# GpSimd takes the gated values and six of nine residual additions; row statistics run one chunk later

## The chip, the cores and the metric

The kernel runs on one core of a Trainium2 chip. The metric is the device time of one execution in microseconds (us). The kernel before takes 293.72 us (median of three runs, 292.77 to 294.92). Engines are called as in the profile: PE (TensorE), DVE (VectorE), ACT (ScalarE), POOL (GpSimd), SP (SyncE, which only issues DMAs here).

## The reference, cut to what matters

Four sequences of 512 tokens and 256 features pass through a block of two parts.

```
x = x + xattn(layernorm(x), ctx, ctx)        # 8 heads of 32, gated linear attention (mLSTM)
x = x + moe(layernorm(x))                    # 32 experts, top 1, capacity 80

head:  D = exp(log_D - rowmax(log_D)),  log_D[i,j] = cs[i] - cs[j] + ig[j]  (j <= i)
       C = (q k^T / sqrt(32)) * D
       h = C / (max(|sum C|, exp(-max log_D)) + 1e-6) @ v
       h = h * rsqrt(mean(h^2) + 1e-6)
moe:   top1 = argmax(softmax(x w_router)); slot = top1*80 + running count of earlier tokens
       y = (silu(x w_gate) * (x w_up)) w_down, times the router's probability; dropped over 80
```

All arithmetic is in float32, but for the one-hot counts.

## The kernel before, in words

Each sequence is cut into CH = 4 chunks of 128 tokens, so there are NT = 16 chunks. Stage one (0 to 36 us) normalizes x, transposes x and ctx and computes the gates. Stage two is the **chunk loop** (36 to 151 us): 16 steps s, one chunk a step. Stage three is its **tail** (151 to 183 us): the last chunks' rows, the last routing and the scatter of all tokens into expert order. Stage four is the **expert loop** (183 to 293 us), 32 experts.

Everything is written by hand in fixed order on each engine, with semaphores between engines. A step does the following, where "pair u" is the two chunks 2u and 2u+1 (pairs 0 to 6; the last two chunks are units 7 and 8 of one chunk each; PAIRS = 7).

- SP (`broadcast_m`) sends a row of maxima to all partitions of one of five `decay` buffers. It may do so when `outputs` of the chunk five earlier is done (`own_done`).
- POOL (`mask_m`, L392) masks that buffer three steps ahead of its use, ACT (`decay_of`, L522) takes the exponentials, one step ahead.
- PE (`scores`, L693) multiplies queries and keys, DVE (`decay_scores`, L1014) multiplies the scores by the decays. PE (`outputs`, L713 and L724) forms the chunk's outputs: the carried part from `state`, and the chunk's own part.
- **Gated values.** `scaled_values` (L1070) multiplies the chunk's values `ve` by a gate of `tok` and gives `vp`. PE (`state_sum`, L738) multiplies ctx by `vp` into `pstate`, and DVE (`update_state`, L1083, L1088, L1093) adds that to the state. Only chunks 0 to 2 of a sequence need it: 12 in all.
- DVE (`combine`, L1028 and L1032 or L1035) adds the two parts of the outputs into `hs`.
- For each pair, DVE (`normalizer`, L1043 to L1052) forms the argument of a power, POOL (`head_scale`, L416) raises it to -1/2 and DVE (`residual`) multiplies `hs` by it (L1103), adds `hs` to the rows `rowsX` (**the residual addition**, L1107) and takes mean and variance of each row (**the row statistics**, L1111, L1114, L1117). POOL (`row_scale`, L424) gives the row's inverse deviation, DVE (`norm_coefs`, L1123 and L1124) two coefficients, and from these ACT normalizes the rows, PE transposes and multiplies them for the router (five steps behind).
- Every four chunks DVE chooses experts and slots (`choose`, `gate_of`, `place`), and POOL (`scatter_rows`, L408) writes 4 chunks of rows to DRAM, with 4 indirect DMAs.

The order that PE follows in a step matters here: scores, then `state_sum`, then the router, then `outputs` of the chunk before:

```
                if s >= 1:
                    scores(s)
                if s % CH < CH - 1:
                    state_sum(s)
                if s >= LAG + 1:
                    ...
                    router(s - LAG - 1)
                if s >= 1:
                    outputs(s - 1)
```

In the tail, DVE finishes units 7 and 8, whose `residual` waits for `head_scale`. On POOL these come behind the two groups of scatters of steps 14 and 15.

Of the kernel before, what the change touches and what calls it, by code (L numbers as in the profile page):

```python
# [24 lines left out]
ALU = mybir.AluOpType  # L25
# [7 lines left out]
P = 128  # L33
# [5 lines left out]
def build(nc, x, ctx_in, ik, ib, fk, fb, w_router, w_gate, w_up, w_down, consts, out):  # L39
    B, S, D = x.shape  # L40
    NH = ik.shape[1]
    HD = D // NH
    H1 = HD + 1
    CH = S // P
    NT = B * CH
# [8 lines left out]
    HB = B // 2  # L54
    HN = NT // 2
# [15 lines left out]
    with ExitStack() as stack:  # L71
# [12 lines left out]
        rowsX = sb("rowsX", [P, NT, ROW])  # L84
# [144 lines left out]


        PAIRS = NT // 2 - 1

        def first(u):

# [12 lines left out]
        def rows_of(u):  # L247
            return slice(first(u), first(u) + chunks_of(u))

        def sums_of(u):  # L250

            return slice(first(u) % 4, first(u) % 4 + chunks_of(u))

        def n_state(n):

            return (n // CH) * (CH - 1) + min(n % CH + 1, CH - 1)
# [114 lines left out]
        def _(pool):  # L371
# [29 lines left out]
            def scatter_rows(b):  # L401

                pool.wait_ge(slot_ready, b + 1)
                if b == 0:
                    pool.wait_ge(init_out, 16)
                    pool.wait_ge(idset, 1)
                for n in range(b * CH, (b + 1) * CH):
                    nc.gpsimd.indirect_dma_start(  # L408
                        out=xbuf, out_offset=bass.IndirectOffsetOnAxis(ap=slot[:, n:n + 1], axis=0),
                        in_=rowsX[:, n, :], in_offset=None, bounds_check=SLOTS - 1,  # L410
                        oob_is_err=False).then_inc(rows_out, 16)
# [8 lines left out]
            def row_scale(u):  # L420

                pool.wait_ge(var_ready, u + 1)
                v = rowsX[:, rows_of(u), D + 1]
                nc.gpsimd.tensor_tensor(v, v, neghalf[:, 0:chunks_of(u)], ALU.pow).then_inc(rstd_ready, 1)  # L424

            for s in range(NT):
                if s + 3 < NT:
                    mask_m(s + 3)
                elif s >= NT - 2:

                    scatter_rows(s - NT + 2)
                if s % 2 == 0 and s >= 2:
                    head_scale((s - 2) // 2)
                if s % 2 == 1 and s >= 3:
                    row_scale((s - 3) // 2)
            for u in (PAIRS, PAIRS + 1):
                head_scale(u)
            for u in (PAIRS, PAIRS + 1):
# [3 lines left out]
            for e in range(E + 2):  # L442
# [6 lines left out]
                d = e - 2  # L449
# [420 lines left out]
        def _(dve):  # L870
# [189 lines left out]
                ins.then_inc(route_step, 1)  # L1060
                dve.wait_ge(route_step, links[0])

            def scaled_values(n):

                b, c = divmod(n, CH)
                dve.wait_ge(ve_ready, n + 1)
                if n_state(n) > 2:
                    dve.wait_ge(state_done, n_state(n) - 2)
                w = tok[:, b // HB, c, b % HB * NH:(b % HB + 1) * NH].unsqueeze(2).broadcast_to([P, NH, H1])
                V.tensor_tensor(vp[:, n_state(n) % 2],  # L1070
                                        ve[:, n % 4, 0:NH * H1].rearrange("p (h d) -> p h d", h=NH), w,
                                        ALU.mult).then_inc(vp_ready, 1)

            def update_state(n):
                k = n_state(n)
                b, c = divmod(n, CH)
# [21 lines left out]
            def residual(u):  # L1098

                dve.wait_ge(r_ready, u + 1)  # L1100
                hv = hs[:, sums_of(u)].rearrange("p c h d -> p (c h) d")[:, :, 0:HD]
                rs = small[:, 4 + u % 2, halves(u)].rearrange("p c h -> p (c h)")
                V.tensor_tensor(hv, hv, rs.unsqueeze(2).broadcast_to([P, NH * chunks_of(u), HD]),  # L1103
                                ALU.mult).then_inc(scaled_ready, 1)
                dve.wait_ge(scaled_ready, u + 1)
                x3 = rowsX[:, rows_of(u), 0:D].rearrange("p c (h d) -> p c h d", h=NH)
                V.tensor_tensor(x3, x3, hs[:, sums_of(u), :, 0:HD], ALU.add).then_inc(norm_step, 1)  # L1107
                dve.wait_ge(norm_step, u + 1)
                ns = range(first(u), first(u) + chunks_of(u))
                for n in ns:  # L1110
                    last = V.bn_stats(st2[:, n % 2, :], rowsX[:, n, 0:D])  # L1111
                link(last)
                for n in ns:
                    last = V.bn_aggr(rowsX[:, n, D:D + 2], st2[:, n % 2, :])  # L1114
                link(last)
                v = rowsX[:, rows_of(u), D + 1]
                V.tensor_scalar(v, v, LN_EPS, None, ALU.add).then_inc(var_ready, 1)  # L1117

            def norm_coefs(u):

                dve.wait_ge(rstd_ready, u + 1)
                mean, rstd = (rowsX[:, rows_of(u), D + i] for i in range(2))
                V.tensor_scalar(bcoef[:, rows_of(u), 0], rstd, 1.0, None, ALU.add)  # L1123
                V.scalar_tensor_tensor(out=bcoef[:, rows_of(u), 1], in0=mean, scalar=-1.0, in1=rstd,  # L1124
                                       op0=ALU.mult, op1=ALU.mult).then_inc(coef_ready, 1)
# [41 lines left out]
                    link(V.tensor_tensor(hotsum[:], hotsum[:], hotpart[:], ALU.add))  # L1167

            dve.wait_ge(cstb_set, 3)
            scaled_values(0)  # L1170
            for s in range(NT):
                if s > CHOSEN and (s - CHOSEN - 1) % CH == 0:
                    gate_of((s - CHOSEN - 1) // CH)
                    place((s - CHOSEN - 1) // CH)
                decay_scores(s)
                if s + 1 == HN:
                    dve.wait_ge(tok_ready, 2)
                    dve.wait_ge(chdec_ready, 2)
                if s + 1 < NT and (s + 1) % CH < CH - 1:
                    scaled_values(s + 1)  # L1180
                if s >= CHOSEN and (s - CHOSEN) % CH == 0:
                    choose((s - CHOSEN) // CH)
                if s % CH < CH - 1:
                    update_state(s)
                if s >= 1:
                    combine(s - 1)
                if s % 2 == 0 and s >= 2:
                    normalizer((s - 2) // 2)
                if s % 2 == 0 and s >= 4:
                    norm_coefs((s - 4) // 2)  # L1190
                if s == NT - 1:
                    normalizer(PAIRS)
                if s % 2 == 1 and s >= 3:
                    residual((s - 3) // 2)

                if s == 0:
                    add_bias(1)
                if s == 1:
                    sum_log_forget(1)
                if s == 2:  # L1200
                    running_max(1)
                    exp_arguments(1)
                if s == 3:
                    select_decays(1)
                if s == 4:
                    copy_decays(1)
# [2 lines left out]
            normalizer(PAIRS + 1)  # L1209
            norm_coefs(PAIRS - 1)  # L1210
            residual(PAIRS)
            residual(PAIRS + 1)
            norm_coefs(PAIRS)
            norm_coefs(PAIRS + 1)
            choose(B - 2)
# [102 lines left out]
```

## Time and profile before

| what | us |
|---|---|
| median of three runs | 293.72 (292.77 to 294.92) |
| the profiled execution | 294.69 |
| its span, first to last instruction | 292.9 |
| DVE busy in the span | 173.3 |
| POOL busy in the span | 125.4 |

A span's views give times from the span's first instruction. The profiled execution took 1.8 us more than its span, and 1.0 us more than the median of the runs. Busy time of DVE is unevenly spread: in 40 equal slices of the span it is at 80% or more in ten in a row, the 14th to the 23rd.

### The profile page before, as it was taken

How to read it: one execution, taken by the hardware profiler on the slowest of the kernel's cores; microseconds unless marked ns; L12 is line 12 of the kernel's file. 1: busy time of each engine (PE TensorE's matmuls, PEld its weight loads, DVE VectorE, ACT ScalarE, POOL GpSimd, SP SyncE). 2: the span in 40 equal slices, each digit the busy share in tenths (PEclk: the TensorE clock that was granted, in tenths of full speed). 3: DMA queues.
4: the chain of work that ended last, by engine and by line, in shares of the span. 5: the costliest groups of instructions: out<-in, count | busy, mean ns of one | idle time of the engine just before them, and what ended most of it. 6: DMA issues, size and time to landing. Idle time of an engine off the chain costs nothing.

```text
span 292.9 us, 4932 instructions
## 1 busy us (share of the span) xinstructions
PE 233.9 (80%) x1540; PEld 197.1 (67%) x1540; DVE 173.3 (59%) x497; ACT 105.4 (36%) x285; POOL 125.4 (43%) x129
## 2 busy tenths in 40 slices
PE   1898859638029996799887649599999999999990
PEld 1897627435017765668746439499999999999980
DVE  3785663998307989999998860224444444444430
ACT  1347589253503867477733542000101010101010
POOL 6230060142015446252587545205555555656452
PEclk9999995987758998979979557759999999999997
DMA  7940393208997899923122024808596978991000
GB/s 206 345 126 4 121 353 110 103 15 243 268 248 226 285 308 285 319 81 115 47 91 93 1 90 141 182 0 265 158 373 188 379 228 314 334 383 51 20 25 17
DMA packets 37674, 52.30 MB, mean 179 GB/s; under 512 B 6387, under 2 KB 22266, under 8 KB 37648
## 3 DMA queue, kind: packets, MB, share of 16 engines
q1 hardware_dynamic: 35344, 47.86, 52.9%
q0 software_dynamic: 2304, 4.12, 4.2%
q8 instruction: 13, 0.21, 0.3%
q14 instruction: 13, 0.11, 0.1%
HBM read 40.92 MB, written 9.58 MB: 172 GB/s over the span
## 4 chain that ended last, share of the span: by engine, by line
PE 49%; DVE 20%; DMA 8%; POOL 6%; issue 6%; SPq 5%; ACT 3%; POOLq 1%; DVEq 0%; ACTq 0%
PE pq L841 22%; PE pq L849 9%; PE pq L693 5%; SPq L296 4%; POOL small L416 4%; DMA qm<-qkT 3%; PE pown L637 3%; PE pown L724 2%; DVE hs L1103 2%; POOL xbuf L408 2%; DVE st L1111 2%; DVE rowsX L1107 1%; DMA rowsX<-in_x_dram 1%; PE pq L678 1%; DMA decay<-mrows 1%
## 5 line engine op out<-in xcount | busy, mean ns | idle before, releaser
L841 PE MATMUL pq<-qkT,W 128*128 128x96 f32 x512 | 69.1, 291 | 0.0
L841 PEld LDWEIGHTS pq<-qkT,W 128*128 128x128 f32 x512 | 67.3, 207 | 0.1
L455 POOL DMA_INDIRECT out_dram<-qkT x32 | 29.2, 912 | 47.5 <-DVE qkT L1252 47.2
L693 PE MATMUL pq<-qm,qkT 128*128 128x512 f32 x64 | 39.0, 741 | 13.1 <-DMA qm<-qkT 13.1
L624 ACT ACTIVATE qkT<-pq 128x160 f32<-128x160 f32 x32 | 9.7, 303 | 96.0 <-PE pq L841 96.0
L392 POOL TENSOR_SCALAR_AFFINE_SELECT decay<-decay 128x1024 f32<-128x1024 f32 x16 | 17.8, 1110 | 52.4 <-DMA decay<-mrows 52.3
L522 ACT ACTIVATE decay<-decay,tok 128x128 f32<-128x128 f32 x128 | 39.0, 387 | 1.2 <-POOL decay L392 1.1
L1243 DVE TENSOR_TENSOR qkT<-pq,qkT 128x160 f32<-128x160 f32 x32 | 10.4, 324 | 48.2 <-ACT qkT L624 48.2
L724 PE MATMUL pown<-ve,decay 128*128 128x96 f32 x256 | 32.7, 284 | 1.2 <-DVE hs L1035 1.2
L849 PE MATMUL pq<-W,qkT 128*80 128x256 f32 x128 | 33.4, 385 | 0.0
L724 PEld LDWEIGHTS pown<-ve,decay 128*128 128x128 f32 x256 | 31.8, 202 | 1.4 <-issue 1.4
L416 POOL TENSOR_TENSOR small<-small,cst 128x16 f32<-128x16 f32 (+1 forms) x9 | 23.9, 2662 | 17.2 <-DVE small L1052 17.2
L693 PEld LDWEIGHTS pq<-qm,qkT 128*128 128x128 f32 x64 | 13.5, 234 | 24.3 <-DMA qm<-qkT 13.6
L1014 DVE SCALAR_TENSOR_TENSOR decay<-pq,decay 128x1024 f32<-128x1024 f32 x16 | 19.6, 1223 | 16.9 <-PE pq L693 14.4
L447 POOL TENSOR_TENSOR qkT<-qkT 80x256 f32<-80x256 f32 x32 | 23.6, 738 | 7.2 <-DVE qkT L1229 6.6
L849 PEld LDWEIGHTS pq<-W,qkT 128*80 128x80 f32 x128 | 17.4, 153 | 4.7 <-issue 0.3
L408 POOL DMA_INDIRECT xbuf<-rowsX,slot x16 | 16.4, 1025 | 9.6 <-DVE slot L1163 4.9
L1252 DVE SCALAR_TENSOR_TENSOR qkT<-pq,qkT 80x256 f32<-80x256 f32 x32 | 15.4, 480 | 7.4 <-PE pq L849 6.7
L1229 DVE TENSOR_SCALAR qkT<-qkT 80x256 f32<-80x256 f32 x32 | 12.8, 401 | 11.0 <-DMA qkT<-xbuf 11.0
L466 ACT COPY qkT<-pq 128x512 f32<-128x512 f32 x16 | 9.2, 583 | 17.7 <-PE pq L678 17.7
L738 PEld LDWEIGHTS pstate<-vp,ctxN 128*128 128x128 f32 x48 | 8.2, 217 | 10.0 <-issue 5.5
L547 ACT COPY xtT<-pmisc 128x256 f32<-128x256 f32 x12 | 4.5, 372 | 26.6 <-PE pmisc L771 26.6
(141 smaller groups left out, 364.9 us busy)
## 6 DMA issues: line engine op xcount, KB each, us to landing
decay<-mrows SPq DMA_DIRECT2D x16, 512.0 KB, 5.5
W<-in_L_ffn_w_gate_dram SPq DMA_DIRECT2D x32, 256.0 KB, 4.9
W<-in_L_ffn_w_up_dram SPq DMA_DIRECT2D x32, 256.0 KB, 5.1
W<-in_L_ffn_w_down_dram SPq DMA_DIRECT2D x32, 256.0 KB, 6.0
xbuf<-xinit SPq DMA_DIRECT2D x1, 2600.0 KB, 17.1
qkT<-xbuf SPq DMA_DIRECT2D x8, 325.0 KB, 3.7
qm<-qkT SPq DMA_DIRECT2D x64, 32.0 KB, 3.6
out_dram<-base SPq DMA_DIRECT2D x16, 128.0 KB, 2.6
```

The source lines that it names most:

```text
L392: nc.gpsimd.affine_select(out=v, in_=v, compare_op=ALU.is_ge, fill=NEG, base=0, pattern=[[0, NH], [1, P]], channel_multiplier=-1).then_inc ...
L408: nc.gpsimd.indirect_dma_start(out=xbuf, out_offset=bass.IndirectOffsetOnAxis(ap=slot[:, n:n + 1], axis=0), in_=rowsX[:, n, :], in_offset= ...
L416: nc.gpsimd.tensor_tensor(small[:, 4 + u % 2, halves(u)].rearrange("p c h -> p (c h)"), small[:, 2 + u % 2, halves(u)].rearrange("p c h -> ...
L447: nc.gpsimd.tensor_tensor(ebase[0:C, e % 4, :], erow[0:C, e % NR, 0:D], ext[0:C, e % 2, :], ALU.add).then_inc(e_base, 1)
L455: nc.gpsimd.indirect_dma_start(out=out_rows, out_offset=bass.IndirectOffsetOnAxis(ap=erow[0:C, d % NR, D + 3:D + 4].bitcast(U32), axis=0), ...
L522: last = nc.scalar.activation(v, v, ACT.Exp, bias=tok[:, f, c, r0 + h:r0 + h + 1])
L693: last = nc.tensor.matmul(pq[:, 2 * (n % 2) + g, :], kT[:, g, chunk(n)], qm[:, n % 2, g].rearrange("p h i -> p (h i)"), start=True, stop=True)
L724: last = nc.tensor.matmul(pown[:, h * H1:h * H1 + CW], decay[:, n % 5, h * P:(h + 1) * P], ve[:, n % 4, h * H1:h * H1 + CW], start=True, s ...
L841: last = nc.tensor.matmul(o_, w, extT[:, e % 2, g, :], start=(g == 0), stop=(g == G - 1))
L849: last = nc.tensor.matmul(pq[0:C, 2 + e % 2, 0:D], ehT[:, e % 2, j, :], W[:, e % NSLOT, 2, j, :], start=(j == 0), stop=(j == G - 1))
L1014: V.scalar_tensor_tensor(out=decay[:, n % 5, :], in0=pq[:, 2 * (n % 2):2 * (n % 2) + 2, :].rearrange("p g i -> p (g i)"), scalar=float(HD) ...
L1252: V.scalar_tensor_tensor(out=eout[0:C, e % 4, :], in0=pq[0:C, 2 + e % 2, 0:D], scalar=erow[0:C, e % NR, D + 2:D + 3], in1=ebase[0:C, e % 4 ...
```

## The change: what it does

`scaled_values` moves from DVE to POOL, all 12 of them. The residual addition of pairs 0 to 5 (`POOL_ADDS` = 6) moves from DVE to POOL as `add_residual`; pair 6 and units 7 and 8 keep it on DVE. The row statistics become a function of their own, `row_stats`: for pairs 0 to 5 it runs one step later than before, on DVE behind `decay_scores` of the next step. On POOL the order within a step is now: mask, `row_scale` (even steps, one step later than before), gated values, `head_scale` (even steps) or residual addition (odd steps), scatters.

```diff
@@ block.gpsimd
+        POOL_ADDS = PAIRS - 1
...
+            def scaled_values(n):
+                b, c = divmod(n, CH)
+                pool.wait_ge(ve_ready, n + 1)
+                pool.wait_ge(tok_ready, n // HN + 1)
+                if n_state(n) > 2:
+                    pool.wait_ge(state_done, n_state(n) - 2)
+                w = tok[:, b // HB, c, b % HB * NH:(b % HB + 1) * NH].unsqueeze(2).broadcast_to([P, NH, H1])
+                nc.gpsimd.tensor_tensor(vp[:, n_state(n) % 2],
+                                        ve[:, n % 4, 0:NH * H1].rearrange("p (h d) -> p h d", h=NH), w,
+                                        ALU.mult).then_inc(vp_ready, 1)
+            def add_residual(u):
+                pool.wait_ge(scaled_ready, u + 1)
+                x3 = rowsX[:, rows_of(u), 0:D].rearrange("p c (h d) -> p c h d", h=NH)
+                nc.gpsimd.tensor_tensor(x3, x3, hs[:, sums_of(u), :, 0:HD], ALU.add).then_inc(norm_step, 1)
+            scaled_values(0)
             for s in range(NT):
                 if s + 3 < NT:
                     mask_m(s + 3)
-                elif s >= NT - 2:
-                    scatter_rows(s - NT + 2)
+                if s % 2 == 0 and 4 <= s < POOL_ADDS * 2 + 4:
+                    row_scale((s - 4) // 2)
+                if s + 1 < NT and (s + 1) % CH < CH - 1:
+                    scaled_values(s + 1)
                 if s % 2 == 0 and s >= 2:
                     head_scale((s - 2) // 2)
-                if s % 2 == 1 and s >= 3:
-                    row_scale((s - 3) // 2)
+                if s % 2 == 1 and 3 <= s < POOL_ADDS * 2 + 3:
+                    add_residual((s - 3) // 2)
+                if s >= NT - 2:
+                    scatter_rows(s - NT + 2)
+            row_scale(PAIRS - 1)
@@ block.vector
-            def scaled_values(n): ...
@@ residual(u)
-                dve.wait_ge(scaled_ready, u + 1)
-                x3 = rowsX[:, rows_of(u), 0:D].rearrange("p c (h d) -> p c h d", h=NH)
-                V.tensor_tensor(x3, x3, hs[:, sums_of(u), :, 0:HD], ALU.add).then_inc(norm_step, 1)
+                if u >= POOL_ADDS:
+                    dve.wait_ge(scaled_ready, u + 1)
+                    x3 = rowsX[:, rows_of(u), 0:D].rearrange("p c (h d) -> p c h d", h=NH)
+                    V.tensor_tensor(x3, x3, hs[:, sums_of(u), :, 0:HD], ALU.add).then_inc(norm_step, 1)
+            def row_stats(u):
                 dve.wait_ge(norm_step, u + 1)
...
             dve.wait_ge(cstb_set, 3)
-            scaled_values(0)
             for s in range(NT):
...
-                if s + 1 < NT and (s + 1) % CH < CH - 1:
-                    scaled_values(s + 1)
+                if s % 2 == 0 and 4 <= s < POOL_ADDS * 2 + 4:
+                    row_stats((s - 4) // 2)
...
                 if s % 2 == 1 and s >= 3:
                     residual((s - 3) // 2)
+                if s == NT - 1:
+                    row_stats(PAIRS - 1)
```

The first place is POOL's queue from step 13 into the tail, before: `row_scale` of pair 5, the four scatters of step 14, `head_scale` of pair 6, the four scatters of step 15, then the powers of the last units.

```order
L424 TENSOR_TENSOR rowsX<-rowsX,cst 128x2 [waits var_ready]
L408 DMA xbuf<-rowsX,slot 2560x260 [waits idset,init_out,slot_ready]
L408 DMA xbuf<-rowsX,slot 2560x260 x3
L416 TENSOR_TENSOR small<-small,cst 128x16 [waits z_ready]
L408 DMA xbuf<-rowsX,slot 2560x260 [waits slot_ready]
L408 DMA xbuf<-rowsX,slot 2560x260 x3
L424 TENSOR_TENSOR rowsX<-rowsX,cst 128x2 [waits var_ready]
L416 TENSOR_TENSOR small<-small,cst 128x8 [waits z_ready] x2
```

The same stretch with the change (L417 is `head_scale`, L425 `row_scale`, L409 the scatter, L435 the gated values, L443 the residual addition):

```order
L435 TENSOR_TENSOR vp<-ve,tok 128x264 [waits state_done,tok_ready,ve_ready]
L443 TENSOR_TENSOR rowsX<-rowsX,hs 128x2x256 [waits scaled_ready]
L425 TENSOR_TENSOR rowsX<-rowsX,cst 128x2 [waits var_ready]
L417 TENSOR_TENSOR small<-small,cst 128x16 [waits z_ready]
L409 DMA xbuf<-rowsX,slot 2560x260 [waits idset,init_out,slot_ready]
L409 DMA xbuf<-rowsX,slot 2560x260 x3
L409 DMA xbuf<-rowsX,slot 2560x260 [waits slot_ready]
L409 DMA xbuf<-rowsX,slot 2560x260 x3
L425 TENSOR_TENSOR rowsX<-rowsX,cst 128x2 [waits var_ready]
L417 TENSOR_TENSOR small<-small,cst 128x8 [waits z_ready] x2
```

The first four scatters stood ahead of `head_scale` of pair 6 and now stand behind it; `row_scale` of pair 6 and the last two `head_scale` come behind all eight.

The second place is POOL's queue in steps 7 to 9 with the change; before, these steps held three masks, one L416 and one L424 only:

```order
L393 AFFINE_SELECT decay<-decay 128x1024 [waits mb_in0]
L435 TENSOR_TENSOR vp<-ve,tok 128x264 [waits state_done,tok_ready,ve_ready]
L443 TENSOR_TENSOR rowsX<-rowsX,hs 128x2x256 [waits scaled_ready]
L393 AFFINE_SELECT decay<-decay 128x1024 [waits mb_in1]
L425 TENSOR_TENSOR rowsX<-rowsX,cst 128x2 [waits var_ready]
L435 TENSOR_TENSOR vp<-ve,tok 128x264 [waits state_done,tok_ready,ve_ready]
L417 TENSOR_TENSOR small<-small,cst 128x16 [waits z_ready]
L393 AFFINE_SELECT decay<-decay 128x1024 [waits mb_in2]
```

Each gated-values product stands behind the mask of the chunk two further on, which waits for a DMA (`mb_in`), and in even steps also behind `row_scale`, which waits for DVE.

## Rows read from the trace of the kernel before

**Rows 1.** Windows by stage: length, busy time by engine, clock, DMA share, GB/s

```profile
36.00:62.50 26.50, 18.31 (x92) 13.48 (x91) 17.50 (x35) 18.79 (x52) 8.77 (x7) 0.87 0.50 166
...
85.90:151.00 65.10, 57.97 (x347) 42.73 (x348) 57.54 (x151) 40.99 (x125) 32.07 (x24) 0.89 0.65 205
151.00:182.70 31.70, 23.03 (x158) 19.64 (x157) 19.78 (x78) 12.04 (x30) 20.32 (x18) 0.71 0.24 83
```

**Rows 2.** The chain that ended last, tail: start, us, what

```profile
159.94 0.72 POOL rowsX L424
160.66 1.63 POOL small L416
162.31 0.44 DVE hs L1103
...
180.23 2.50 DMA xbuf<-rowsX,slot
```

**Rows 3.** DVE groups by form, 86 to 151 us: busy, mean ns, idle before

```profile
L1103 DVE TENSOR_TENSOR hs<-hs,small 128x512 f32<-128x512 f32 x5 | 5.2, 1034 | 0.7 <-POOL small L416 0.6
...
L1070 DVE TENSOR_TENSOR vp<-ve,tok 128x264 f32<-128x264 f32 x7 | 3.5, 503 | 0.0
L1107 DVE TENSOR_TENSOR rowsX<-rowsX,hs 128x512 f32<-128x512 f32 x5 | 3.5, 692 | 0.2
```

**Rows 4.** POOL groups by form, whole span

```profile
L447 POOL TENSOR_TENSOR qkT<-qkT 80x256 f32<-80x256 f32 x32 | 23.6, 738 | 7.2 <-DVE qkT L1229 6.6
L416 POOL TENSOR_TENSOR small<-small,cst 128x16 f32<-128x16 f32 x7 | 20.7, 2957 | 17.2 <-DVE small L1052 17.2
...
L408 POOL DMA_INDIRECT xbuf<-rowsX,slot x16 | 16.4, 1025 | 9.6 <-DVE slot L1163 4.9 <-issue 4.7
```

**Rows 5.** POOL in order of time, tail: start, us, line, what, idle before

```profile
145.75 1.18 POOL L408 DMA_INDIRECT xbuf<-rowsX,slot  x1 [0.59 <-issue]
...
150.94 2.93 POOL L416 TENSOR_TENSOR small<-small,cst 128x16 f32<-128x16 f32 x1 [0.17 <-DVE small L1052]
154.07 1.05 POOL L408 DMA_INDIRECT xbuf<-rowsX,slot  x1 [0.20 <-issue]
...
157.97 1.46 POOL L408 DMA_INDIRECT xbuf<-rowsX,slot  x1 [0.30 <-issue]
159.94 0.72 POOL L424 TENSOR_TENSOR rowsX<-rowsX,cst 128x2 f32<-128x2 f32 x1 [0.51 <-DVE rowsX L1117]
```

**Rows 6.** POOL in order of time, the loop's masks

```profile
39.77 1.09 POOL L392 TENSOR_SCALAR_AFFINE_SELECT decay<-decay 128x1024 f32<-128x1024 f32 x1 [0.54 <-DMA decay<-mrows]
...
86.50 1.09 POOL L392 TENSOR_SCALAR_AFFINE_SELECT decay<-decay 128x1024 f32<-128x1024 f32 x1 [13.32 <-DMA decay<-mrows]
...
104.20 1.09 POOL L392 TENSOR_SCALAR_AFFINE_SELECT decay<-decay 128x1024 f32<-128x1024 f32 x1
...
109.89 1.09 POOL L392 TENSOR_SCALAR_AFFINE_SELECT decay<-decay 128x1024 f32<-128x1024 f32 x1 [1.28 <-DMA decay<-mrows]
```

**Rows 7.** DVE in order of time, steps 5 to 9

```profile
89.74 1.23 DVE L1014 SCALAR_TENSOR_TENSOR decay<-pq,decay 128x1024 f32<-128x1024 f32 x1 [13.84 <-PE pq L693]
...
104.28 1.56 DVE L1103 TENSOR_TENSOR hs<-hs,small 128x512 f32<-128x512 f32 x1 [0.59 <-POOL small L416]
...
107.74 1.22 DVE L1014 SCALAR_TENSOR_TENSOR decay<-pq,decay 128x1024 f32<-128x1024 f32 x1
...
110.70 0.32 DVE L1043 SCALAR_TENSOR_TENSOR small<-hs 128x16 f32<-128x16 f32 x1
...
112.40 0.18 DVE L1052 SCALAR_TENSOR_TENSOR small<-small 128x16 f32<-128x16 f32 x1
...
115.11 0.42 DVE L1035 COPY hs<-pown 128x264 f32<-128x264 f32 x1
```

**Rows 8.** PE in order of time, steps 1, 8 and 9

```profile
43.49 1.22 PE L738 MATMUL pstate<-vp,ctxN 128*128 128x132 f32 x4 [2.72 <-DVE state L1083]
...
104.98 0.61 PE L738 MATMUL pstate<-vp,ctxN 128*128 128x132 f32 x4
...
106.33 1.92 PE L724 MATMUL pown<-ve,decay 128*128 128x96 f32 x16
...
110.02 0.61 PE L738 MATMUL pstate<-vp,ctxN 128*128 128x132 f32 x4
...
110.89 1.95 PE L724 MATMUL pown<-ve,decay 128*128 128x96 f32 x16
```

More of the change, by code:

```diff
@@ L1061, in link @@
                 dve.wait_ge(route_step, links[0])
[L1063 to L1072, printed above, removed]
             def update_state(n):
@@ L1188, in _ @@
                     normalizer((s - 2) // 2)
-                if s % 2 == 0 and s >= 4:
+                if s % 2 == 0 and 4 <= s < POOL_ADDS * 2 + 4:
                     norm_coefs((s - 4) // 2)
@@ L1211, in _ @@
             residual(PAIRS)
+            row_stats(PAIRS)
             residual(PAIRS + 1)
+            row_stats(PAIRS + 1)
             norm_coefs(PAIRS)
```

## The prediction

> **What bounds the kernel now.** I read the windows by stage first [rows 1]. In the chunk loop from 85.9 to 151 us DVE is busy 57.5 of 65.1 us, and 3.8 of the rest pass before its first instruction there at 89.74 [rows 7]: it works 94% of the time that follows. PE is busy 58.0, but that counts overlapping matmuls. POOL is busy 32.1 of 65.1. So in this stage the change moves work from the fullest engine to one that is half empty. In the tail, 151 to 182.7, DVE is busy 19.8 of 31.7, POOL 20.3: no engine is full, and what counts is the chain. The chain of waits [rows 2] runs there through POOL: L424 at 159.94, L416 behind it, and DVE's L1103 of unit 7 right after. It goes on to the last routing and the last scatter, whose DMA lands at 182.7. The expert loop begins only then and does not care how it came to that point, so each us that the tail's POOL chain moves is a us of the kernel.
>
> **What leaves DVE.** Seven products L1070 (503 ns) and five additions L1107 (692 ns) in the loop's full part: 3.5 + 3.5 = 7.0 us [rows 3], some 6 of it start to start, since DVE's instructions overlap by about 0.1. The statistics are as long as before, only later.
>
> **What POOL gets.** The trace has no such product or addition of 128 partitions on POOL. The nearest is the expert loop's L447: 738 ns for 256 columns [rows 4], 2.9 ns a column. By it a product of 264 columns takes 0.76 us and an addition of 512 columns 1.4, if part of the 738 is fixed cost, or 1.48 if none is. The lower bound is DVE's own: 0.42 and 0.69. I take 0.77 and 1.4: in the full part 7 x 0.77 + 5 x 1.4 = 12.4 us more, 44.5 of 65.1. POOL does not become full. What it becomes is late, because its queue is in order.
>
> **The loop, one pair worked through (steps 7 to 9).** POOL's power for pair 2 ends at 104.2 as before; a mask follows at 104.20, and beside it L1103 takes 1.56 us instead of some 0.69, so it ends at 105.85 [rows 6, 7]. DVE now goes straight to L1014 of step 8 at 105.9, which stood at 107.74: 1.8 us gained. But on POOL the gated values come behind that mask: 105.3 + 0.77 = 106.1. PE's L738 stood at 104.98, so it and L724 behind it move by 1.1, and L724 ends at 109.35 instead of 108.25 [rows 8]. POOL's addition ends at 107.5, DVE's statistics (1.15 us) at 108.65, state and carried part take DVE to 109.5, and the sum `hs` waits for PE until 109.4 and ends at 110.0. L1043 can start 0.7 earlier than its 110.70. There the next mask, landed at 109.89, holds it until 111.0, as the mask of 104.20 held L1103. The pair's last L1052 ends at 112.6, where it stood at 112.40 plus 0.18 [rows 7]. The pair gains nothing; without the mask's hold it would gain 0.7. In step 9 the product follows mask (111.0), `row_scale` (0.7) and its own 0.77: 112.5, against L738 at 110.02. L724 behind it ends at 115.3 instead of 112.8; DVE takes its result at 115.11 [rows 7, 8], so 2.3 us of slack are eaten and 0.2 lost. In later pairs some of the 0.7 shows. For the whole loop, up to the last L1052 of pair 6, I take a gain of 0.3 us. Bounds: 6 us, all that leaves DVE; and a loss of 7 x 1.1 = 7.7 us, if each of the seven products were as late as in step 8 and nothing absorbed it.
>
> The trace shows this hold only for masks against DVE's instructions. The Trainium skill (GPSIMD Engine Reference, Key points) says more: GpSimd shares its SBUF interfaces with VectorE and contends with VectorE instructions that have two SBUF inputs. By that rule the 12.4 us of new products and additions hold DVE too, as the masks do; the trace cannot confirm it, as no DVE instruction with two SBUF inputs is beside an L447. It is a rival below.
>
> **The first steps.** The first product went at once on DVE. On POOL it follows the third mask, 39.77 + 1.09 [rows 6], and ends at 41.7. PE's first L738 and the scores of step 1 wait for it; they fall into the 2.7 us that PE was idle before 43.49 [rows 8]. The granted clock averages 0.87 of 2.4 GHz there [rows 1], so PE is partly at its lower level of 1.2 GHz. They cost 0.5 + 1.9 us at the higher level, up to twice that at the lower, so PE reaches the second L738 at 44.1 to 46.5 instead of 43.49. It has then been busy longer and should be back at the higher level sooner. What hangs on it, through DVE's gate sums, is a DMA chain that ends at 85.9. I take +0.3; ends 0 and +1.5.
>
> The row scale of pair 0 now waits behind the mask at 86.50, with it DVE's coefficients, until 88.4. DVE had nothing to do until 89.74 [rows 6, 7]. This costs nothing as long as that DMA does not land 1.3 us later.
>
> **The tail.** Before, the four scatters of step 14 started at 145.75, while POOL would have waited for pair 6's normalizer, until 150.94 [rows 5]. They cost nothing there. Now they stand behind `head_scale` of pair 6. That one waits for the same normalizer, so POOL idles until 150.6 and then has, in a row: the power (2.93), eight scatters instead of four, then L424 of pair 6 and the two last L416. A scatter takes 1.03 us and 0.3 of issue [rows 4, 5]; the four from 154.07 to 159.43 took 5.4. Four more: 5.1 to 5.4. So POOL reaches L424 at 159.43 + 5.1 = 164.5, less the loop's gain. L424 stood at 159.94, after 0.51 us of waiting for DVE's variance, which is long there now. The shift is 159.43 + 5.1 - 159.94 = 4.6; with the quickest spacing seen in these rows it is 4.1. I take 4.4. L416 of unit 7 and L1103 behind it move by the same.
>
> **Sum.** 4.4 (tail) + 0.3 (first steps) - 0.3 (loop) = +4.4 us. The profiled execution took 294.69 us, so its like would take 299.1. It was 1.0 above the median of the runs, 293.72, and against that I forecast **298.1 us**, 1.5% slower. With the loop between a gain of 2 and a loss of 2 the forecast's own range is 296 to 300.
>
> **Rivals.**
> - *Freed DVE passes through.* If DVE's fullness alone sets the loop's length, all 6 us are gained: 293.72 + 4.7 - 6 = 292.4, no slower. For it: DVE is 94% busy. Against it: L1103 waits for POOL [rows 7], L738 now comes behind masks that wait for DMAs, and the 1.8 us gained at step 8 are gone at step 9. It decides once the loop gains over 4.7 us. Chance 0.12.
> - *Half of it.* A gain of 3 us, if the mask's holds fall otherwise: 293.72 + 4.7 - 3 = 295.4. Chance 0.15.
> - *Late products and holds.* POOL's products hold PE each step, and its additions hold DVE's two-input instructions, by the rule above. At half of the lower bound the loop loses 3.9: 293.72 + 4.7 + 3.9 = 302.3. For it: the mask at 109.89 shows how a product gets 2.5 us late. Against it: PE has slack of that size in step 9. Chance 0.15.
> - *The scatters are hidden after all.* If DVE's chain to unit 7 were late by itself, or four scatters issued back to back were much quicker, the move would cost nothing and the time be 293.7. Against it: POOL's row at 159.94 is on the chain and waited only 0.51. Chance 0.08.
>
> The forecast itself has 0.50. This kernel's measurements can tell 1%, 2.9 us, from no change. Slower by more than that: the forecast (nearly all of it) and the late products, 0.64. Faster by more than 1% needs a gain of over 7.6 us in the loop, more than leaves DVE, so only what I have misread gives it: 0.06. Within 1%: 0.30. The range that leaves out 2 in 10 is 293.2 to 301.8.
>
> **What the new profile would show.** (1) Tail: POOL idle ahead of pair 6's `head_scale`, eight scatters in a row after it, and its `row_scale` at 164 to 165. (2) The last L1052 of pair 6 (now L1076) at 150.3 to 151. (3) PE's `state_sum` released by POOL's products, at 106 and 112.5. (4) POOL's products at 0.77 and additions at 1.4 us. (5) L1014 of step 5 at 89.7 to 90.5. The prediction fails if the loop ends 2 us or more sooner or later than 150.6, most likely through the length of POOL's additions or through holds on DVE, or if L1103 of unit 7 is released by something other than POOL.

## The result: 1.8% slower

The changed kernel takes 298.84 us (median of 10 runs, 296.43 to 302.76), the kernel before in the same comparison 293.51 us (10 runs, 291.22 to 294.92). The ratio is 1.0181, with a 95% interval of 1.0135 to 1.0227: 5.3 us slower. Forecast were 298.1 us and a range of 293.2 to 301.8. The profiled execution of the changed kernel has a span of 297.9 us, 5.0 more than before. Medians here and below are over all runs of a kernel, while a ratio is taken over those within 1.5% of its fastest, so the two can differ; the profiles of three experiments (scatters in front, the first run of scatters behind, products early) are of executions above that mark, late mainly at their start.

The windows by stage of the changed kernel (length, busy time and count of PE, PEld, DVE, ACT, POOL, then PE's granted clock, DMA share, GB/s):

```profile
36.00:62.50 26.50, 18.28 (x97) 13.04 (x94) 14.72 (x32) 19.22 (x52) 10.67 (x10) 0.87 0.53 175
...
85.90:151.00 65.10, 55.38 (x347) 41.28 (x346) 52.25 (x138) 41.64 (x126) 40.03 (x33) 0.95 0.60 191
151.00:187.00 36.00, 22.71 (x151) 18.88 (x150) 20.38 (x82) 12.04 (x30) 24.41 (x22) 0.68 0.24 81
```

In the chunk loop DVE is relieved as meant, from 57.5 us busy to 52.3, and POOL has 40.0 instead of 32.1 [rows 1]. The stage is no shorter for it. The tail holds most of the loss: in the two profiles the changed kernel is 0.9 us ahead where step 5 begins, loses 1.5 from there to the end of the loop, and 4.6 in the tail. POOL in order of time there:

```profile
146.28 0.71 POOL L425 TENSOR_TENSOR rowsX<-rowsX,cst 128x2 f32<-128x2 f32 x1 [1.93 <-DVE rowsX L1134]
151.56 2.90 POOL L417 TENSOR_TENSOR small<-small,cst 128x16 f32<-128x16 f32 x1 [4.58 <-DVE small L1076]
154.65 1.20 POOL L409 DMA_INDIRECT xbuf<-rowsX,slot  x1 [0.19 <-issue]
...
164.30 0.97 POOL L409 DMA_INDIRECT xbuf<-rowsX,slot  x1 [0.30 <-issue]
165.29 0.75 POOL L425 TENSOR_TENSOR rowsX<-rowsX,cst 128x2 f32<-128x2 f32 x1
166.00 3.24 POOL L417 TENSOR_TENSOR small<-small,cst 128x8 f32<-128x8 f32 x2
```

POOL idles 4.6 us in front of `head_scale` of pair 6 (L417 at 151.56), and then issues eight scatters in a row. `row_scale` of pair 6 starts at 165.29, where it started at 159.94 [rows 5], and has waited for nothing but its own queue. Of these 5.35 us, 0.62 come from the loop's end (151.56 against 150.94) and 4.7 from the queue. The chain of waits passes through the same place:

```profile
164.30 0.97 POOL xbuf L409
165.29 0.75 POOL rowsX L425
166.04 1.62 POOL small L417
167.68 0.44 DVE hs L1116
```

Before, L424 was released by DVE's statistics (L1117), after 0.51 us of waiting [rows 5], and the chain to it led over DVE's residual; now it leads over the scatters. From here to the last slots both kernels run alike.

The new work on POOL, groups by form over the whole span:

```profile
L435 POOL TENSOR_TENSOR vp<-ve,tok 128x264 f32<-128x264 f32 x12 | 8.4, 698 | 2.0 <-ACT ve L534 2.0
L443 POOL TENSOR_TENSOR rowsX<-rowsX,hs 128x512 f32<-128x512 f32 x6 | 7.1, 1178 | 2.7 <-DVE hs L1116 2.7
```

### The profile page after: what moved, and what is told of

Same layout as the page of the kernel before. It is cut to its first block, busy times and chain, and to the rows that moved or that the text cites. A ratio compares the mean times of both kernels' runs of the same rounds, so it can differ in the third digit from the quotient of the medians.

```text
span 297.9 us, 4933 instructions
## 1 busy us (share of the span) xinstructions
PE 235.3 (79%) x1540; PEld 198.0 (66%) x1540; DVE 163.7 (55%) x479; ACT 105.6 (35%) x285; POOL 140.3 (47%) x147
## 4 chain that ended last, share of the span: by engine, by line
PE 48%; DVE 14%; POOL 9%; DMA 9%; issue 9%; SPq 6%; ACT 3%; POOLq 1%; DVEq 0%; ACTq 0%
PE pq L865 21%; PE pq L873 9%; PE pq L717 5%; POOL xbuf L409 4%; SPq L297 4%; PE pown L661 3%; PE pown L748 3%; DMA qm<-qkT 3%; POOL small L417 2%; DMA decay<-mrows 2%; DMA rowsX<-in_x_dram 2%; PE pq L702 1%; POOL decay L393 1%; DVE st L1128 1%; DVE decay L1038 1%
## 5 line engine op out<-in xcount | busy, mean ns | idle before, releaser
L717 PE MATMUL pq<-qm,qkT 128*128 128x512 f32 x64 | 37.0, 708 | 7.2 <-DMA qm<-qkT 7.2
L1263 DVE TENSOR_TENSOR qkT<-pq,qkT 128x160 f32<-128x160 f32 x32 | 10.4, 324 | 48.2 <-ACT qkT L648 48.2
L748 PE MATMUL pown<-ve,decay 128*128 128x96 f32 x256 | 33.4, 288 | 1.2 <-DVE hs L1059 1.2
L748 PEld LDWEIGHTS pown<-ve,decay 128*128 128x128 f32 x256 | 32.6, 206 | 1.4 <-issue 1.4
L417 POOL TENSOR_TENSOR small<-small,cst 128x16 f32<-128x16 f32 (+1 forms) x9 | 23.9, 2661 | 14.0 <-DVE small L1076 14.0
L471 POOL TENSOR_TENSOR qkT<-qkT 80x256 f32<-80x256 f32 x32 | 23.6, 737 | 7.1 <-DVE qkT L1249 6.5
L1038 DVE SCALAR_TENSOR_TENSOR decay<-pq,decay 128x1024 f32<-128x1024 f32 x16 | 19.6, 1223 | 11.4 <-PE pq L717 8.0
L717 PEld LDWEIGHTS pq<-qm,qkT 128*128 128x128 f32 x64 | 12.6, 218 | 17.2 <-issue 9.5
L409 POOL DMA_INDIRECT xbuf<-rowsX,slot x16 | 16.3, 1021 | 9.3 <-DVE slot L1180 4.9
L762 PE MATMUL pstate<-vp,ctxN 128*128 128x132 f32 x48 | 9.5, 329 | 8.3 <-POOL vp L435 8.2
```

The lines of the kernel that those rows point to most:

```text
L409: nc.gpsimd.indirect_dma_start(out=xbuf, out_offset=bass.IndirectOffsetOnAxis(ap=slot[:, n:n + 1], axis=0), in_=rowsX[:, n, :], in_offset= ...
L417: nc.gpsimd.tensor_tensor(small[:, 4 + u % 2, halves(u)].rearrange("p c h -> p (c h)"), small[:, 2 + u % 2, halves(u)].rearrange("p c h -> ...
L471: nc.gpsimd.tensor_tensor(ebase[0:C, e % 4, :], erow[0:C, e % NR, 0:D], ext[0:C, e % 2, :], ALU.add).then_inc(e_base, 1)
L717: last = nc.tensor.matmul(pq[:, 2 * (n % 2) + g, :], kT[:, g, chunk(n)], qm[:, n % 2, g].rearrange("p h i -> p (h i)"), start=True, stop=True)
L748: last = nc.tensor.matmul(pown[:, h * H1:h * H1 + CW], decay[:, n % 5, h * P:(h + 1) * P], ve[:, n % 4, h * H1:h * H1 + CW], start=True, s ...
L762: last = nc.tensor.matmul(pstate[:, g * w:(g + 1) * w], ctxN[:, n, g * P:(g + 1) * P], vp[:, k % 2, g * HG:(g + 1) * HG, :].rearrange("p h ...
```

## The result of each run, and how it is read

Two things are used for each experiment: its time, and three stretches of its one profile. The **start** is when PE begins the scores of step 5, released by a DMA. The **loop** (here only the part from step 5 on) runs from there to `head_scale` of pair 6 on POOL, the **tail** from there to PE's first transpose of the experts. Times of before differ from comparison to comparison (medians 293.5, 293.4, 292.3 and 291.3 us), so each run is set against the kernel before on its own chip.

| kernel | time, before beside it | start | loop | tail |
|---|---|---|---|---|
| before | 293.5 | 85.9 | 65.0 | 35.8 |
| the change | 298.8, 293.5 | 85.0 | 66.6 | 40.4 |
| the change, again | 298.2, 291.3 | 83.5 | 65.3 | 40.3 |
| change, scatters in front | 294.6, 293.4 | 86.6 | 65.2 | 35.8 |
| before, scatters behind | 301.1, 293.4 | 87.2 | 65.9 | 40.8 |
| before, scatters behind, again | 298.3, 291.3 | 82.7 | 65.4 | 40.5 |
| change, front, products early | 294.6, 293.4 | 87.3 | 67.7 | 35.7 |
| before, step-15 scatters late | 295.1, 293.4 | 85.1 | 66.2 | 36.1 |
| before, multiply for power | 290.1, 292.3 | 83.4 | 63.3 | 35.0 |
| change, front, multiply | 294.2, 292.3 | 85.9 | 65.4 | 35.0 |
| before, half of L724 | 292.7, 292.3 | 83.0 | 66.8 | 35.2 |
| change, front, half of L724 | 292.6, 292.3 | 85.7 | 63.0 | 35.3 |
| change, front, additions only | 295.1, 291.3 | 84.1 | 67.9 | 35.2 |
| before with products on POOL | 294.9, 291.3 | 86.1 | 65.8 | 36.0 |

The four profiles of a loop that is the same as before's (before, scatters behind twice, step-15 scatters late) lie at 65.0 to 66.2 us, so a single loop is known to about 1 us. Their mean is 65.6. The tail is far steadier: where the first scatters stand in front of `head_scale`, it lies between 35.0 and 36.1 us in all ten profiles, those of kernels that change something in it included.

## Experiments on the tail

**Scatters in front again.** In the changed kernel:

```diff
                 if s + 3 < NT:
                     mask_m(s + 3)
+                if s == NT - 2:
+                    scatter_rows(0)
                 if s % 2 == 0 and 4 <= s < POOL_ADDS * 2 + 4:
                     row_scale((s - 4) // 2)
...
-                if s >= NT - 2:
-                    scatter_rows(s - NT + 2)
+                if s == NT - 1:
+                    scatter_rows(1)
```

> The changed kernel with one thing put back: the four scatters of step 14 stand again in front of head_scale of pair 6 (and of row_scale of pair 5). Theory A (the moved scatters cost it): row_scale of pair 6 starts at about 160.7 us, where DVE's variance of pair 6 is ready, instead of 165.3, so the time falls by 4.6 us, from 298.8 to 294.2, within 1% of the kernel before. Theory B (late products and held VectorE instructions in the loop cost it, and the scatters are hidden by something else in the tail): under 1.5 us come back, 297.5 or more.

Measured: 294.55 us (10 runs), ratio to before 1.0035 (0.9993 to 1.0077). 4.3 us of the 5.3 are back. POOL in the tail of this run:

```profile
150.09 0.79 POOL L425 TENSOR_TENSOR rowsX<-rowsX,cst 128x2 f32<-128x2 f32 x1
151.74 2.91 POOL L417 TENSOR_TENSOR small<-small,cst 128x16 f32<-128x16 f32 x1 [0.85 <-DVE small L1078]
...
158.72 1.45 POOL L409 DMA_INDIRECT xbuf<-rowsX,slot  x1 [0.30 <-issue]
160.68 0.72 POOL L425 TENSOR_TENSOR rowsX<-rowsX,cst 128x2 f32<-128x2 f32 x1 [0.51 <-DVE rowsX L1136]
```

`row_scale` is at 160.68 and waits 0.51 us for DVE, as in the kernel before. Theory B falls.

**Scatters behind, and nothing else.** In the kernel before, `scatter_rows(0)` follows `head_scale` in step 14:

```diff
-                elif s >= NT - 2:
-                    scatter_rows(s - NT + 2)
+                elif s == NT - 1:
+                    scatter_rows(1)
                 if s % 2 == 0 and s >= 2:
                     head_scale((s - 2) // 2)
+                if s == NT - 2:
+                    scatter_rows(0)
```

> The kernel before with one thing changed: the four scatters of step 14 stand behind head_scale of pair 6, all other work as before. Theory A: row_scale of pair 6 moves from 159.9 to 164.5 us and the time rises by 4.6 us, from 293.5 to 298.1. Theory B: POOL's place in the tail is not what ends last, under 1 us, 294.5 or less.

Measured: 301.11 us over only four runs, three of them at 300.9 to 302.2 and one at 292.42; no ratio came of it. The tail is 40.8 us long, 5.0 more than before. So it was run again, beside the changed kernel:

> The kernel before with only the step-14 scatters behind head_scale of pair 6, again, since its first four runs lay between 292.4 and 302.2 us. The tail, from head_scale of pair 6 to PE's first matmul of the experts, was 40.8 us there, 35.8 in the kernel before. Theory A: it is 40.5 to 41 again, and the time 4 to 5 us above the kernel before on the same chip. Theory B: the time within 1.5 us of the kernel before.

> The changed kernel itself, beside the scatters-only kernel on one chip. Theory A (the moved scatters are the loss, the loop is even): both are equal within 1.5 us. Theory B (products and additions on POOL add their own loss in the loop): the changed kernel is 2 us or more slower than the scatters-only kernel.

Measured: scatters behind alone 298.33 us, ratio 1.0298 (1.0236 to 1.0360); the changed kernel 298.16 us, ratio 1.0282 (1.0203 to 1.0362), before 291.29. The two are the same within 0.2 us. The order of four DMA instructions, without any move of arithmetic, gives the time of the whole change. The tail is 4.5 to 5.0 us longer by it. POOL in the tail of the second run:

```profile
148.04 2.90 POOL L416 TENSOR_TENSOR small<-small,cst 128x16 f32<-128x16 f32 x1 [5.74 <-DVE small L1053]
...
162.44 3.24 POOL L416 TENSOR_TENSOR small<-small,cst 128x8 f32<-128x8 f32 x2
```

POOL waited 5.7 us, and the next L416 comes 14.4 us later; before it was 9.7 (150.94 to 160.66) [rows 2, 5]. One thing stays open: on this chip both kernels stand 7 us above the kernel before, though the tail explains 4.7. The kernel before was not profiled on that chip, so in which stage it was 2.3 us quicker there is not known.

**The other scatters, later.** In the kernel before, the scatters of step 15 go behind the last powers:

> The kernel before with the four scatters of step 15 moved out of the way too: behind the last powers, into the 4.9 us that POOL waits there for the next slots. Theory A (the tail follows POOL's queue): head_scale of unit 7 starts at 157.2 us instead of 160.7, and what is then late is DVE, whose normalizer of unit 8 ends at 162.1 us; the residual of unit 7 starts at once there instead of at 162.3, that of unit 8 about when POOL's power of unit 8 ends, 163.8: 0 to 0.5 us sooner at the variance, and 0.2 us lost where the scatters fill the gap: 293.0 to 293.7. Theory B (POOL does not matter there): 293.5, no difference.

Measured: 295.13 us, ratio 1.0065 (1.0026 to 1.0104); the tail is 36.1 us instead of 35.8. POOL:

```profile
159.78 0.70 POOL L424 TENSOR_TENSOR rowsX<-rowsX,cst 128x2 f32<-128x2 f32 x1 [5.53 <-DVE rowsX L1117]
160.44 3.25 POOL L416 TENSOR_TENSOR small<-small,cst 128x8 f32<-128x8 f32 x2
```

The kernel left the place at `row_scale`: POOL waits 5.53 us for DVE, and L416 of unit 7 behind it is no sooner than before (160.4). My expectation, 157.2, forgot that `row_scale` of pair 6 stands in front of that L416 and waits for DVE. Nothing is gained, and the moved scatters take 0.3 us; of the 1.8 us between the medians the tail explains no more than that, and the rest is open. With that the tail has no slack on either side: one scatter group fits in front of `head_scale`, one behind it.

## Experiments on the loop

With the scatters in front, DVE has 5 us less to do and the loop is as long as before. Why?

**Products ahead of the mask.** POOL does the gated values first in each step:

> The changed kernel with the scatters of step 14 in front again and, within each step, the gated values ahead of the mask instead of behind it, so that no product waits for a mask's DMA or for the row scale. In the profile of the changed kernel PE waited 8.2 us in 5 places for these products. Theory A (the loop's gain is eaten by the coupling of PE to POOL's queue): the waits of the state product for POOL vanish from step 3 on, and 1 to 3 us come off against the run with the scatters alone put back: 291 to 293. Theory C (the loop is set by the chain from the power on POOL over residual, addition and statistics back to the next power, and by the clock of PE, not by the products): within 1 us of that run, 293.5 to 295.

Measured: 294.58 us, ratio 0.9998 (0.9954 to 1.0041), the same as the run with only the scatters in front (294.55, beside the same before). In the loop PE no longer waits for `vp` at all; it waits for other things. Waits from 86 to 155 us in this run (engine, line, waited for: us in total, times, longest):

```profile
PE pq L719 <- DMA qm<-qkT: 12.0, 1, 12.0
...
PE pmisc L797 <- ACT logits L587: 6.2, 5, 1.8
DVE decay L1040 <- PE pq L719: 6.2, 6, 1.6
```

DVE, never kept waiting by the scores in mid-loop in the kernel before, waits for them in six places. That comes with the change and not with this order: with only the scatters in front it waits 2.7 us in four places. Theory C holds as far as it says that the products' lateness is not the bound.

**Power replaced by a multiplication**, in both kernels:

```diff
-  neghalf[:, 0:NH * chunks_of(u)], ALU.pow).then_inc(r_ready, 1)
+  neghalf[:, 0:NH * chunks_of(u)], ALU.mult).then_inc(r_ready, 1)
```

> The kernel before with head_scale's power replaced by a multiplication of the same shape (the output is not the reference's): what POOL does between a normalizer and its residual falls from 2.9 us to some 0.2. In the tail the 1.6 us power of unit 7 is on the chain, so 1.5 us come off there whatever holds. Theory D (VectorE alone sets the loop): in the loop VectorE waited for that power once, 0.6 us, so at most 1 us more: 291 to 292. Theory E (the chain from normalizer over POOL's power to residual and back sets it): a share of 2.7 us per pair, five pairs, 8 us or more off: 285 or less.

> The changed kernel with the step-14 scatters in front again, and head_scale's power replaced by a multiplication (the output is not the reference's). Tail: 1.5 us off, as in the kernel before. Theory E (with 7 us taken from VectorE, the chain through POOL's power is what the loop follows): the loop is shortened by 4 us or more, 289 or less. Theory P (PE is what the loop then follows, POOL's power costs only the 1.7 us that VectorE's L1118 waited for it): 291 to 292.5.

Measured: 290.07 us in the kernel before (loop 63.3) and 294.20 with the change and the scatters in front (loop 65.4); before 292.25. These are four runs each, before's seven lay between 287.03 and 296.18, and no ratio came of them, here or in the next experiment; the loops carry the argument. With 2.7 us less on POOL per pair the changed loop is not shortened. That the chain through the power sets it (theory E: 8 us or 4 us off) falls for both kernels. In the kernel before some 2 us came off, more than the one wait of 0.6 had promised (theory D allowed 1); in the changed one nothing did, against the 1.7 that DVE had waited, so theory P's 291 to 292.5 was missed too. The tail got 0.8 us shorter in both, not 1.5.

**Half of the own outputs left out**, in both kernels:

```diff
-                for h in range(NH):
+                for h in range(0, NH, 2):
                     last = nc.tensor.matmul(pown[:, h * H1:h * H1 + CW], ...
```

> The kernel before with every second one of the eight matmuls L724 of a chunk left out (the output is not the reference's): PE has 0.9 us less in each of 16 steps at its higher clock. Theory D (VectorE alone sets the loop of the kernel before): within 1.5 us of it, 292 to 293.5. Theory P (PE and VectorE take turns in setting it): 2.5 us off or more, 291 or less.

> The changed kernel with the step-14 scatters in front again and every second matmul of the own outputs left out (the output is not the reference's). Theory P (what VectorE was freed of does not show because PE, 58 of 65 us busy, takes over as the bound): the loop is shortened clearly more than the same cut does in the kernel before, by 2 us or more beyond it, 288 to 290. Theory E (the chain through POOL): the same cut gives no more here than there, 292 or more.

Measured: 292.68 us and 292.55, before 292.25. The times alone do not tell P from E, and P's 288 to 290 was not reached. The loops differ: 66.8 us in the kernel before, no less than uncut (65.0 to 66.2), and 63.0 with the change, 2.2 to 3.6 less than uncut (65.2 to 66.6). The kernel before gained nothing from a quicker PE; its waits, first as it was and then cut:

```profile
PE pmisc L771 <- ACT logits L561: 6.2, 5, 2.3
```

```profile
PE pmisc L771 <- ACT logits L561: 13.0, 7, 3.4
```

What PE saves it waits for at the next link with ACT and DVE. With the change these waits grow as well, from 4.6 to 10.2 us, but some of the saving is passed on. That fits theory D for the kernel before (DVE alone sets its loop) and theory P for the changed one (PE and DVE take turns once DVE has 5 us less). It is not shown. It rests on one profile of each, and the two loops gain differently by 2.8 to 5.4 us where a loop is known to about 1. There is also a rival that no run separates: PE's granted clock was 0.86 in the cut loop of before and 0.94 in the other, and PE was busy 51.9 and 48.2 us there for the same matmuls, nearly as much as the loops differ. In the times the difference of the loops does not appear, because the start with the change was 2.7 us later than the other (85.7 against 83.0); the next section looks at that.

**The two moves apart.** Only the additions and late statistics on POOL; and only the products, in the kernel before:

> The changed kernel with the step-14 scatters in front again and the gated values back on VectorE: only the six additions are on POOL, and the statistics one step later. Theory A (the loop's length does not follow what leaves VectorE, and the products' lateness on PE costs nothing that counts): loop, from PE's first scores at 85 us to head_scale of pair 6, 65 to 66.5 us as in the kernel before, time 293 to 294.5. Theory Q (the products on POOL eat what the additions give): 1.5 to 3 us off against the run with both on POOL, 291.5 to 293.

> The kernel before with the gated values on POOL, behind the mask of each step, and nothing else: additions and statistics stay on VectorE, the scatters where they were. Theory A: loop 65 to 66.5 us, time 293 to 294.5. Theory Q (each product that is late for PE costs): loop longer than 67 us, time 295 or more.

Measured: additions only 295.07 us, ratio 1.0179 (1.0085 to 1.0273), loop 67.9; products only 294.94, ratio 1.0144 (1.0059 to 1.0229), loop 65.8. Four runs each, on the chip where before was quickest (291.29). Neither move shortens the loop. Theory Q misses for the additions and its 67 us for the products; theory A misses the loop of the additions by 1.4, and its times by 0.6 and 0.4. Why the loop with the additions alone is the longest of all is open. No version here that computes the same output is quicker than the kernel before.

## The first steps, from all profiles

Of the 14 profiles, 7 have the first products on DVE and 7 on POOL. From POOL's first mask to its first `head_scale` it takes 20.2 to 23.6 us in the one group (mean 21.6) and 21.8 to 23.5 in the other (mean 22.5): 0.9 us more with the products on POOL. As the first group alone spreads over 3.4 us, this difference is uncertain by 0.6 (one standard error), and none at all is not excluded. PE in the first steps of the second run of the changed kernel:

```profile
42.02 1.25 PE L762 MATMUL pstate<-vp,ctxN 128*128 128x132 f32 x4 [3.58 <-POOL vp L435]
43.06 3.62 PE L717 MATMUL pq<-qm,qkT 128*128 128x512 f32 x4
```

and of the second run with only the scatters moved:

```profile
40.18 1.88 PE L694 MATMUL pq<-qm,qkT 128*128 128x512 f32 x4
44.38 0.69 PE L739 MATMUL pstate<-vp,ctxN 128*128 128x132 f32 x4 [2.32 <-DVE state L1084]
44.90 1.92 PE L725 MATMUL pown<-ve,decay 128*128 128x96 f32 x16
```

PE waits 3.6 us for POOL's first product, and its next scores take 3.62 us, at 1.2 GHz (granted clock 0.50 from 42 to 46 us). With the products on DVE the scores come before the wait, at 2.4 GHz, 1.88 us, and the wait is 2.3 us. After it PE sometimes kept the higher level, as here (granted clock 1.00 from 44 to 48 us), and sometimes not: 0.50 in the profile of before, whose L738 after 2.72 us of idling took 1.22 us [rows 8]. The length of the wait does not settle it: in the run with only the additions PE kept the level over 2.73 us of idling, and in the kernel before with a multiplication it had fallen after 2.31. The Trainium skill (TensorE: Matmul & The Clock Gate, Part 1) says that PE's clock falls to half when it idles and comes back once it is busy again; the rows agree where it fell (granted clock 0.50 after 3.6 us of idling, 1.00 from 48 us on). The profile that the prediction started from was one of the longer ones in this stretch, 23.4 us against the mean of 21.6.

## Why the prediction was right, and where it was off

- **The tail** was the forecast's main term: 4.4 us, in a range of 4.1 to 4.6. The 4.1 does not follow from its rows: at their closest spacing, 1.27 us from scatter to scatter, its own sum still gives 4.6. Measured: tails of 40.4 and 40.3 us against 35.8, 4.6; putting the order back returned 4.3 us of time. `row_scale` was foreseen at 164 to 165 and stood at 165.3, as the loop ended 0.6 later and not 0.3 sooner. The reason holds as given: a queue that is idle because of a wait was given its filler behind the wait. The rival that the scatters are hidden after all is out.
- **The loop** was taken at a gain of 0.3. It came out even: 66.6 and 65.3 us, and 65.2 with the scatters in front, mean 65.7, against the mean of 65.6. The rival that 6 us of freed DVE time pass through is out, and so is half of it. In the profiled run the pair that the prediction worked through went as foreseen, with next to nothing gained: counted from each kernel's own start, `head_scale` of pair 3 comes at 26.65 us instead of 26.74. That the sum over the whole loop came out near nothing is in part luck, since the later pairs went otherwise. In the same run `head_scale` is 0.4 us ahead at pair 4 (40.16 instead of 40.51) and 1.2 behind at pair 5 (54.05 instead of 52.84). In between PE waits 1.9 us for DVE's slot work, runs at the lower level (granted clock 0.50 from 127 to 129 us) and takes 2.83 us for L748 instead of 1.92, and DVE's L1056 waits 1.84 us for it:

```profile
126.01 1.00 PE L773 MATMUL pmisc<-wr,xtT 128*128 128x96 f32 x4 [1.87 <-DVE lwork L1174]
...
127.74 2.83 PE L748 MATMUL pown<-ve,decay 128*128 128x96 f32 x16
```

```profile
130.68 0.43 DVE L1056 TENSOR_TENSOR hs<-pown,carried 128x264 f32<-128x264 f32 x1 [1.84 <-PE pown L748]
```

  The kernel before loses as much to the clock there (0.50 from 125 to 128 us), but on its scores, for which DVE does not wait:

```profile
124.21 3.10 PE L693 MATMUL pq<-qm,qkT 128*128 128x512 f32 x4
```

  So it is not that the change brought the lower clock, but where it fell; in the second run of the changed kernel that L748 took 1.92 us. The prediction had the takers wrong in part. It set PE's lateness down to POOL's products; those waits are there (2.7 us, 3 times), but taking them away changed nothing. What eats the gain is not shown. PE's own work, which I had set aside with half a sentence, "that counts overlapping matmuls", is the likeliest taker.
- **POOL's products**, which release PE's `state_sum`, were foreseen at 106.1 and 112.5 and end near 105.0 and 111.5, in a profile that started 0.9 us sooner. POOL is a little quicker than thought: 0.63 us for an undisturbed product (taken: 0.77) and 1.18 for an addition (taken: 1.4), between DVE's 0.42 and 0.69 and the scaled 0.76 and 1.48.
- **The first steps** were probably mis-sized: +0.3 taken, ends 0 and 1.5; measured 0.9, uncertain by 0.6, between the means of seven profiles each, and against the one profile used a gain of 1.0 (22.4 against 23.4 us). Two of the signs that were named missed by a little: L1038 of step 5 (L1014 before) starts at 88.8 instead of 89.7 to 90.5, and the last L1076 of pair 6 ends at 151.5 instead of 150.3 to 151.
- **The hold** that the prediction drew from the mask's row is there for POOL's products too. DVE and POOL in the changed kernel:

```profile
141.98 1.11 DVE L1116 TENSOR_TENSOR hs<-hs,small 128x512 f32<-128x512 f32 x1 [0.40 <-POOL small L417]
```

```profile
141.91 0.63 POOL L435 TENSOR_TENSOR vp<-ve,tok 128x264 f32<-128x264 f32 x1
```

  L1116 takes 1.11 us instead of 0.68 and ends 0.55 after the product. The Trainium skill's rule (GPSIMD Engine Reference, Key points) is borne out here; its price is small. All five L1116 of the loop took 4.8 us, where L1103 took 5.2 [rows 3], because masks had held them before. The rival built on it, 302.3 us, did not come.

In sum 4.6 + 0.9 + about 0 = 5.5 us against the measured 5.3; forecast were 4.4 + 0.3 - 0.3. Only the 4.6 of this sum is known well.

## What to carry to other kernels

When work is added to an in-order queue, look at what stands before and after each wait there: a filler that cost nothing in front of a wait costs its full length behind it, and four instructions that compute nothing were 4.3 us of this change's 5.3 us of loss. Busy time taken from the fullest engine can be worth nothing, as 5 us of DVE's were here; where the next engine is as full (PE with 58.0 us beside DVE's 57.5, of 65.1) [rows 1], test with a cut on it in both kernels, and with more than one profile of each, so that the clock cannot pass for the effect. And start a sum from more than one profile where the length of a stretch varies from execution to execution.

## What the runs showed of the hardware

- The hold between POOL and DVE is not only for DVE instructions with two tensors from SBUF. In the changed kernel L1134, a one-input instruction of 2 columns, took 1.09 us beside a mask, where it otherwise takes 0.17:

```profile
134.73 1.09 POOL L393 TENSOR_SCALAR_AFFINE_SELECT decay<-decay 128x1024 f32<-128x1024 f32 x1 [1.77 <-DMA decay<-mrows]
```

```profile
134.75 1.09 DVE L1134 TENSOR_SCALAR rowsX<-rowsX 128x2 f32<-128x2 f32 x1
```

- It goes both ways: two of the products took 1.05 and 1.06 us instead of 0.63, beside L1116.
- The first steps of one and the same program, from 37 to 60 us, took 20.2 to 23.6 us from execution to execution, in step with PE's clock: the mean granted clock from 42 to 52 us was 1.00 in the profile with 20.2 us, 0.83 in those with 20.6 and 20.8, and 0.66 in those with 23.4 and 23.6. With only the additions moved it was 22.0 us at 0.83, so the clock is not all of it.
- A power of 16 columns took 2.9 us on POOL and one of 8 columns 1.6; a multiplication in its place took 0.2 to 0.6 us for the 16 columns.
